# Householder loop of an 8-core graph network kernel: the next row is taken from the product's bank unscaled, and its factors are divided out after the loop

## The chip, the cores and the metric

The kernel runs on the 8 cores of one Trainium2 chip, four on each of two dies, with one launch. The batch of 128 graphs is split, 16 on each core; the 120×120 adjacency matrix is the same for all, and every core computes its eigenvectors for itself. No core waits for another. The metric is device time in microseconds (us) of the slowest core.

## The reference, cut to what matters

```
def reference(x, adj, ...):
    h = relu(layernorm(x))
    x = x + _L0_gnn_ref(h, adj, ...)       # needs the eigenvectors U
    h = relu(layernorm(x))
    return x + _L1_gnn_ref(h, adj, ...)    # no eigenvectors

def _L0_gnn_ref(features, A, ...):
    degv = A.sum(axis=0) + A.sum(axis=1) - diagonal(A)
    dinv = degv ** (-0.5)
    Ln = dinv[:, None] * (diag(degv) - A) * dinv[None, :]
    _, U = eigh(Ln)                         # 120 x 120
    agg = einsum('vn,bvd->bnd', U, features)
    ...                                     # two dense layers, a non-local block
    return einsum('nv,bvd->bnd', U, z) + z
```

The kernel's `eigh` first makes `Ln` tridiagonal with 118 Householder reflections, then finds the eigenvalues and vectors of the tridiagonal matrix and turns them back with the product of the reflections.

## The kernel before, in words

`eigensolver` has three blocks: the Laplacian, the Householder loop, and the search in the tridiagonal matrix; after them come the graphs in pipelined groups. The change touches the second block alone, which runs from about 28 to 356 us of the profiled execution. There each engine has its own program, written out by hand, in which semaphores `hh[...]` order the work: an engine executes its instructions strictly in the order written, and a wait holds all that stands behind it.

The loop has `STEPS` = 118 steps. In step j the row x (`rowx[j % 2]`, the same row in all 120 partitions, of which the columns `rest` = j+1 to 119 are alive, so 119 at first and 2 at the end) is the next row to be eliminated. A step does this:

- VectorE (L337 to L341): the sum of squares `s2` of x (`sq`; an instruction with `accum_out` shows in the trace with a second row, DVE_READ_ACCUMULATOR, that writes the sum out), the diagonal pick `xsum`, and the sign. ScalarE takes the root `norm` (L281). VectorE makes `inv` = 1/norm (L350), `nbeta` (L356), and the reflection's vector in column form, `vcol` (L361), then the two pivots `ab` (L363) and `off` (L365), side by side in `pivot_pair`, and one reciprocal of both (L367).
- GpSimd (POOL in the profile): `alpha` (L223), `xcol` (L225), the row's first element (`v0`, L229), the update of `qt`, the product of the reflections (L217, called as `turn_q` for the step before), and `vcn` (L234).
- TensorE: y = x times the matrix `mat` into the bank `ps_y` (L254, needs `mat` and `xcol`), p = v times `mat` (L258), r = v times `qt` (L263, needs the update of `qt`), a copy of `mat` into the bank `ps_m` (L266), two warming products, the two rank-one products that update the matrix (L270 and L271, need `u_row` and `vn_row`), and three warming products. A warming product (`warm`, L61) multiplies zeros into a bank that nobody reads.
- VectorE again: the inner product `vy` of y and x (`junk_y`, L371), the scalars `cs`, `half`, `vyh`, `nt`, `nh` (L374 to L383), the next row `nxt` = nt·x − ys (L388), `u_row` (L391).
- ScalarE: `ys` = y scaled by 1/off (L289), `vn_row` (L290), the next step's root, then `mat` out of `ps_m` (L295), and `q_add` (L299).

After the loop VectorE gathers the diagonal and the off-diagonal out of the two row tiles and `pivot_pair` (L397 to L399).

## Time and profile before

| | us |
|---|---|
| median of the runs | 881.62 (880.59 to 882.64, 2 runs) |
| the profiled execution's own time | 881.35 |
| its span on core 0, the slowest | 879.3 |
| spans of the other cores | 865.2 to 879.0 |
| mean granted TensorE clock, core 0 | 0.904 of full |

All rows below are of core 0 of this execution; times count from the span's start. Engines: PE is TensorE's products, PEld its weight loads, DVE VectorE, ACT ScalarE, POOL GpSimd. A row of the timeline gives the start and the duration of an instruction. Instructions of one engine overlap in their pipeline, so the distance from one start to the next (called spacing here) can be shorter than the duration. A shape such as 120x61 means 120 partitions with 61 elements each. In brackets stands how long the engine was idle before, and what ended that. Where x2 or x3 stands, several products of a line are merged, and the duration is that from the first start to the last end.

### The profile page before, as it was taken

How to read it: one execution, taken by the hardware profiler on the slowest of the kernel's cores; microseconds unless marked ns; L12 is line 12 of the kernel's file. 1: busy time of each engine (PE TensorE's matmuls, PEld its weight loads, DVE VectorE, ACT ScalarE, POOL GpSimd, SP SyncE). 2: the span in 40 equal slices, each digit the busy share in tenths (PEclk: the TensorE clock that was granted, in tenths of full speed). 3: DMA queues.
4: the chain of work that ended last, by engine and by line, in shares of the span. 5: the costliest groups of instructions: out<-in, count | busy, mean ns of one | idle time of the engine just before them, and what ended most of it. 6: DMA issues, size and time to landing. Idle time of an engine off the chain costs nothing. (4 is left out here: it accounts for less than half of the span.)

```text
span 879.3 us, 15329 instructions; the slowest of 8 cores (865.2 to 879.3 us)
## 1 busy us (share of the span) xinstructions
PE 744.3 (85%) x3862; PEld 526.5 (60%) x3862; DVE 654.5 (74%) x4398; ACT 337.6 (38%) x1065; POOL 208.4 (24%) x712
## 2 busy tenths in 40 slices
PE   0589999999999999375777638889999999999797
PEld 0366666666777777255563514457766776676485
DVE  1599999999999999893999884654467367546515
ACT  0244444444444444344453202333234334333331
POOL 0255555555444444212230100000000000000000
PEclk9999999999999999675868557878999999999999
DMA  8500000000000000010300003000001100300101
GB/s 171 105 2 1 3 2 1 2 1 2 2 3 1 2 1 2 1 48 1 92 5 0 1 4 86 1 0 1 1 1 45 45 1 1 90 1 1 45 1 45
DMA packets 11218, 18.04 MB, mean 21 GB/s; under 512 B 2441, under 2 KB 3075, under 8 KB 11131
## 3 DMA queue, kind: packets, MB, share of 16 engines
q1 hardware_dynamic: 11131, 17.07, 7.9%
q8 instruction: 31, 0.51, 0.2%
q14 instruction: 56, 0.46, 0.2%
HBM read 13.14 MB, written 3.93 MB: 19 GB/s over the span
## 5 line engine op out<-in xcount | busy, mean ns | idle before, releaser
L61 PE MATMUL hh_warm<-idle 128*128 128x256 bf16 x610 | 108.2, 278 | 21.7 <-DVE junk L310 21.7
L61 PEld LDWEIGHTS hh_warm<-idle 128*128 128x128 bf16 x610 | 51.0, 99 | 38.4 <-DVE junk L310 22.0
L671 DVE SCALAR_TENSOR_TENSOR pivot_table<-q_inv,fold_noff,pivot_table 120x12 f32<-120x12 f32 (+1 forms) x354 | 68.7, 236 | 0.0
L289 ACT ACTIVATE y_scaled<-hh_y,off_and_ab_inv 120x119 f32<-120x119 f32 (+58 forms) x118 | 36.7, 311 | 73.9 <-DVE junk_y L371 73.9
L1407 POOL TENSOR_TENSOR rs<-ve,half_power 120x1 f32<-120x1 f32 x16 | 8.8, 548 | 236.8 <-DVE ve L1747 236.8
L270 PE MATMUL hh_matrix<-u_row,vn_row 1*120 1x120 f32 x236 | 54.6, 310 | 9.8 <-DVE u_row L391 6.8
L666 DVE RECIPROCAL q_inv<-pivot_table 120x12 f32<-120x12 f32 (+1 forms) x354 | 59.6, 209 | 0.1
L281 ACT ACTIVATE hh_c_norm<-hh_c_s,half_power 120x1 f32<-120x1 f32 x118 | 34.8, 295 | 60.7 <-DVE junk L337 60.7
L270 PEld LDWEIGHTS hh_matrix<-u_row,vn_row 1*120 1x120 f32 x236 | 33.0, 176 | 40.0 <-DVE u_row L391 40.0
L254 PE MATMUL hh_y<-mat_a,hh_c_xcol 120*120 120x120 f32 x236 | 55.1, 315 | 1.2 <-POOL hh_c_xcol L225 1.2
L217 POOL TENSOR_TENSOR qt<-qt,q_add 120x120 f32<-120x120 f32 x118 | 53.3, 452 | 11.2 <-ACT q_add L299 4.3
L1097 PE MATMUL front_y<-w,front_ht 128*120 128x128 f32 x128 | 31.9, 428 | 18.3 <-ACT front_ht L1075 18.3
L254 PEld LDWEIGHTS hh_y<-mat_a,hh_c_xcol 120*120 120x120 f32 x236 | 33.5, 180 | 19.7 <-ACT mat_a L295 11.9
L266 PE MATMUL hh_matrix<-mat_a,ident 120*120 120x120 f32 x236 | 44.0, 268 | 0.0
L271 PE MATMUL hh_matrix<-vn_row,u_row 1*120 1x120 f32 x236 | 43.4, 263 | 0.0
L299 ACT ACTIVATE q_add<-hh_r,hh_c_vcn 120x120 f32<-120x120 f32 x118 | 41.8, 355 | 0.2
L1097 PEld LDWEIGHTS front_y<-w,front_ht 128*120 128x120 f32 x128 | 27.1, 307 | 23.6 <-ACT front_ht L1075 23.6
L1611 ACT ACTIVATE prob<-bank,nmax 128x256 f32<-128x256 f32 x64 | 29.5, 471 | 29.2 <-DVE nmax L1719 29.1
L295 ACT ACTIVATE mat_a<-hh_matrix 120x118 f32<-120x118 f32 (+58 forms) x118 | 25.9, 220 | 37.7 <-PE hh_matrix L271 37.7
L1643 ACT ACTIVATE z_t<-bank 128x480 f32<-128x480 f32 x32 | 18.0, 576 | 50.1 <-PE bank L1499 24.9
L223 POOL TENSOR_TENSOR hh_c_alpha<-row_even,nudges 120x1 f32<-120x1 f32 x59 | 21.9, 372 | 62.5 <-DVE row_even L388 34.1
L1487 PE MATMUL bank<-prob_t,gt 128*120 128x512 f32 x64 | 32.9, 639 | 2.4 <-issue 1.5
(452 smaller groups left out, 2116.0 us busy)
## 6 DMA issues: line engine op xcount, KB each, us to landing
front_x<-in_x SPq DMA_DIRECT2D x1, 3840.0 KB, 24.7
x<-in_x SPq DMA_DIRECT2D x16, 240.0 KB, 5.3
out<-x SPq DMA_DIRECT2D x16, 240.0 KB, 2.6
raw<-in_L_gnn_W_lang SPq DMA_DIRECT2D x1, 1024.0 KB, 6.8
raw<-in_L_gnn_W_grav SPq DMA_DIRECT2D x1, 1024.0 KB, 6.5
raw<-in_L_gnn_W_O SPq DMA_DIRECT2D x1, 1024.0 KB, 7.3
raw<-in_L_gnn_W_V SPq DMA_DIRECT2D x1, 1024.0 KB, 10.6
w<-in_L_gnn_W SPq DMA_DIRECT2D x2, 256.0 KB, 25.1
```

The source lines that it names most:

```text
L61: nc.tensor.matmul(bank[:, 0:WARM_COLUMNS], idle[:, 0:P], idle[:, 0:WARM_COLUMNS], start=True, stop=True)
L217: G.tensor_tensor(qt[:, :], qt[:, :], q_add[:, :], ALU.subtract).then_inc(hh["qt"], 1)
L254: nc.tensor.matmul(ps_y[0:N, 0:N], c["xcol"][:, 0:1].to_broadcast([N, N]), mat[:, 0:N], start=True, stop=True).then_inc(hh["y"], 1)
L266: nc.tensor.matmul(ps_m[0:N, 0:N], ident[0:N, 0:N], mat[:, 0:N], start=True, stop=False)
L270: nc.tensor.matmul(ps_m[0:N, 0:N], vn_row[:, :], u_row[:, 0:N], start=False, stop=False)
L271: nc.tensor.matmul(ps_m[0:N, 0:N], u_row[:, :], vn_row[:, 0:N], start=False, stop=True).then_inc(hh["upd"], 1)
L281: A(c["norm"][:, :], c["s2"][:, :], ACT.Sqrt, bias=keep.half_power[0:N, 4:5]).then_inc(hh["norm"], 1)
L289: A(ys[:, rest], ps_y[0:N, rest], ACT.Copy, scale=pair_inv[:, 0:1]).then_inc(hh["ys"], 1)
L299: A(q_add[:, :], ps_r[0:N, 0:N], ACT.Copy, scale=c["vcn"][:, 0:1]).then_inc(hh["qm"], 1)
L666: V.reciprocal(qinv[g][:, 0:per], table[:, i - 1, part[g]]).then_inc(s_inv[g], 1)
L671: V.scalar_tensor_tensor(table[:, i, part[g]], qinv[g][:, 0:per], fold_e2[:, i - 1:i], table[:, i, part[g]], ALU.mult, ALU.add).then_inc(s ...
L1097: last = nc.tensor.matmul(front.yb[0:N, 0:HID], htf[:, c, :], w1[:, c, :], start=(c == 0), stop=(c == DC - 1))
```

## The change

The matrix product y is now made with x divided by its norm (`xunit`, one more instruction on GpSimd), and the next row is taken straight from the bank: nxt = gain·x − y, with no division by `off` and no scaled copy `ys`. Each row therefore carries a factor against the true one; after the loop five new instructions on VectorE divide it out (`unscale`). In a step VectorE's `cs`, `half` and `nt` are replaced by `shares` (one instruction, ahead of `junk_y`) and `gain`; `turn` and `s2m` become one instruction of two columns, `ab` and `off` too; the reciprocal has one column. The order at the end of the step changes from `nh`, next row, `u_row` to next row, `nh`, `u_row`. On ScalarE `ys` goes, and `vn_row` waits for the reciprocal and `v0` and no longer for `vy`. On TensorE the copy of `mat` stands ahead of the wait for `qt` and no longer behind it, there are eight warming products before the loop, and three in place of two in the middle of the steps 0 to 31.

```diff
             for j in range(STEPS):          # GpSimd
...
+                pool.wait_ge(hh["inv"], n)
+                pool.wait_ge(hh["xcol"], n)
+                G.tensor_tensor(c["xunit"][:, :], c["xcol"][:, :], inv_row[:, j:j + 1], ALU.mult).then_inc(hh["xunit"], 1)
...
+            warm(8)                         # TensorE
             for j in range(STEPS):
...
-                pe.wait_ge(hh["xcol"], n)
-                nc.tensor.matmul(ps_y[0:N, 0:N], c["xcol"][:, 0:1].to_broadcast([N, N]), mat[:, 0:N],
+                pe.wait_ge(hh["xunit"], n)
+                nc.tensor.matmul(ps_y[0:N, 0:N], c["xunit"][:, 0:1].to_broadcast([N, N]), mat[:, 0:N],
                                  start=True, stop=True).then_inc(hh["y"], 1)
...
+                nc.tensor.matmul(ps_m[0:N, 0:N], ident[0:N, 0:N], mat[:, 0:N], start=True, stop=False)
 
                 if j:
                     pe.wait_ge(hh["qt"], j)
                 nc.tensor.matmul(ps_r[0:N, 0:N], vcols[j % 2][:, 0:1].to_broadcast([N, N]), qt[:, :],
                                  start=True, stop=True).then_inc(hh["r"], 1)
-
-                nc.tensor.matmul(ps_m[0:N, 0:N], ident[0:N, 0:N], mat[:, 0:N], start=True, stop=False)
-                warm(2)
+                warm(WARM_MIDDLE if j >= LONG_ROWS else WARM_MIDDLE + 1)
...
-                act.wait_ge(hh["vy"], n)    # ScalarE
-                A(ys[:, rest], ps_y[0:N, rest], ACT.Copy, scale=pair_inv[:, 0:1]).then_inc(hh["ys"], 1)
-                A(vn_row[:, rest], rowx[j % 2][0:1, rest], ACT.Copy, scale=pair_inv[0:1, 1:2]).then_inc(hh["vn"], 1)
+                act.wait_ge(hh["rcp"], n)
+                act.wait_ge(hh["v0"], n)
+                A(vn_row[:, rest], rowx[j % 2][0:1, rest], ACT.Copy, scale=c["iab"][0:1, 0:1]).then_inc(hh["vn"], 1)
...
-                V.tensor_scalar(c["turn"][:, :], c["mask"][:, :], -2.0, 1.0, ALU.mult, ALU.add)     # VectorE
-                V.scalar_tensor_tensor(c["s2m"][:, :], c["mask"][:, :], HUGE, c["s2"][:, :], ALU.mult, ALU.add)
+                V.scalar_tensor_tensor(parts[:, 1:3], if_masked[:, :], c["mask"][:, 0:1], facts[:, 0:2],
+                                       ALU.mult, ALU.add).then_inc(hh["turn"], 1)
+                dve.wait_ge(hh["inv"], n)
                 dve.wait_ge(hh["nsign"], n)
...
-                V.scalar_tensor_tensor(ab, c["alpha"][:, :], c["nbeta"][:, 0:1], c["s2m"][:, :],
-                                       ALU.mult, ALU.add)
-                V.tensor_tensor(off, c["turn"][:, :], c["nbeta"][:, :], ALU.mult).then_inc(hh["off"], 1)
-                dve.wait_ge(hh["off"], n)
-                V.reciprocal(pair_inv[:, :], pivot_pair[:, :, j]).then_inc(hh["rcp"], 1)
+                dve.wait_ge(hh["turn"], n)
+                V.scalar_tensor_tensor(ab_and_off, parts[:, 0:2], nbeta, parts[:, 2:4], ALU.mult, ALU.add)\
+                    .then_inc(hh["ab"], 1)
+                dve.wait_ge(hh["ab"], n)
+                V.reciprocal(c["iab"][:, :], ab).then_inc(hh["rcp"], 1)
+                dve.wait_ge(hh["rcp"], n)
+                V.tensor_scalar(shares[:, :], facts[:, 2:4], c["iab"][:, 0:1], 0.5, ALU.mult, ALU.mult)\
+                    .then_inc(hh["shares"], 1)
 
                 dve.wait_ge(hh["y"], n)
                 dve.wait_ge(hh["v0"], n)
                 V.scalar_tensor_tensor(junk_y[:, rest], ps_y[0:N, rest], 1.0, x[:, rest], ALU.mult, ALU.mult,
                                        accum_out=c["vy"][:, :]).then_inc(hh["vy"], 1)
...
                 dve.wait_ge(hh["vy"], n)
...
+                V.tensor_tensor(c["gain"][:, :], c["vy"][:, :], c["iab"][:, :], ALU.mult).then_inc(hh["gain"], 1)
+                dve.wait_ge(hh["shares"], n)
+                V.tensor_tensor(c["vyh"][:, :], c["vy"][:, :], shares[:, 0:1], ALU.mult).then_inc(hh["vyh"], 1)
+                dve.wait_ge(hh["gain"], n)
+                V.scalar_tensor_tensor(nxt[:, rest], x[:, rest], c["gain"][:, 0:1], ps_y[0:N, rest],
+                                       ALU.mult, ALU.subtract).then_inc(hh["x"], 1)
                 dve.wait_ge(hh["vyh"], n)
                 dve.wait_ge(hh["p"], n)
...
+                V.scalar_tensor_tensor(c["nh"][:, :], ps_p[0:N, j + 1:j + 2], shares[:, 1:2], c["vyh"][:, :],
                                        ALU.mult, ALU.add).then_inc(hh["nh"], 1)
...
-                dve.wait_ge(hh["ys"], n)
-                dve.wait_ge(hh["nt"], n)
-                V.scalar_tensor_tensor(nxt[:, rest], x[:, rest], c["nt"][:, 0:1], ys[:, rest],
-                                       ALU.mult, ALU.subtract).then_inc(hh["x"], 1)
```

## Rows read from the trace of the kernel before

**Rows 1.** The page's first line.
```profile
span 879.3 us, 15329 instructions; the slowest of 8 cores (865.2 to 879.3 us)
```
**Rows 2.** Busy time by stretch: stretch, length, busy per engine (instructions), granted clock, DMA.
```profile
35.00:48.00 13.00, 11.17 (x73) 7.90 (x73) 12.72 (x105) 5.78 (x20) 6.54 (x21) 1.00 0.01 2
...
200.00:300.00 100.00, 97.54 (x651) 71.01 (x650) 96.90 (x959) 48.05 (x191) 48.94 (x192) 1.00 0.01 2
```
**Rows 3.** Timeline of one middle step, VectorE: start, duration, engine, line, operation.
```profile
200.21 0.22 DVE L371 SCALAR_TENSOR_TENSOR junk_y<-hh_y,row_even 120x61 f32<-120x61 f32 x1
200.35 0.08 DVE L371 DVE_READ_ACCUMULATOR junk_y<-hh_y,row_even 120x1 f32 x1
...
200.68 0.22 DVE L383 SCALAR_TENSOR_TENSOR hh_c_nh<-hh_p,hh_c_half,hh_c_vyh 120x1 f32<-120x1 f32 x1
...
200.83 0.28 DVE L388 SCALAR_TENSOR_TENSOR row_odd<-row_even,hh_c_nt,y_scaled 120x61 f32<-120x61 f32 x1
...
201.03 0.26 DVE L391 SCALAR_TENSOR_TENSOR u_row<-row_even,hh_c_nh,hh_p 1x61 f32<-1x61 f32 x1
...
201.22 0.20 DVE L337 SCALAR_TENSOR_TENSOR junk<-row_odd 120x60 f32<-120x60 f32 x1
...
201.93 0.15 DVE L353 TENSOR_SCALAR hh_c_turn<-hh_c_mask 120x1 f32<-120x1 f32 x1
...
202.06 0.21 DVE L356 SCALAR_TENSOR_TENSOR hh_c_nbeta<-hh_c_s2sign,hh_c_inv,hh_c_nsign 120x1 f32<-120x1 f32 x1
...
202.31 0.24 DVE L361 SCALAR_TENSOR_TENSOR v_column_odd<-ident,hh_c_nbeta,hh_c_xcol 120x1 f32<-120x1 f32 x1
...
202.47 0.21 DVE L363 SCALAR_TENSOR_TENSOR off_and_ab<-hh_c_alpha,hh_c_nbeta,hh_c_s2m 120x1 f32<-120x1 f32 x1
202.60 0.15 DVE L365 TENSOR_TENSOR off_and_ab<-hh_c_turn,hh_c_nbeta 120x1 f32<-120x1 f32 x1
...
202.78 0.17 DVE L367 RECIPROCAL off_and_ab_inv<-off_and_ab 120x2 f32<-120x2 f32 x1
202.87 0.22 DVE L371 SCALAR_TENSOR_TENSOR junk_y<-hh_y,row_odd 120x60 f32<-120x60 f32 x1
```
**Rows 4.** Timeline of the same step: TensorE, ScalarE and GpSimd, and the reciprocal `inv`.
```profile
201.35 0.46 PE L270 MATMUL hh_matrix<-u_row,vn_row 1*120 1x120 f32 x2
...
201.65 0.19 POOL L225 TENSOR_TENSOR hh_c_xcol<-hh_c_xsum,nudges 120x1 f32<-120x1 f32 x1
...
201.79 0.16 DVE L350 RECIPROCAL hh_c_inv<-hh_c_norm 120x1 f32<-120x1 f32 x1
...
202.06 0.22 ACT L295 ACTIVATE mat_a<-hh_matrix 120x60 f32<-120x60 f32 x1 [0.30 <-PE hh_matrix L271]
...
202.33 0.47 PE L254 MATMUL hh_y<-mat_a,hh_c_xcol 120*120 120x120 f32 x2
...
202.60 0.45 POOL L217 TENSOR_TENSOR qt<-qt,q_add 120x120 f32<-120x120 f32 x1
```
**Rows 5.** Timeline, the last step of the loop.
```profile
353.12 0.46 PE L254 MATMUL hh_y<-mat_a,hh_c_xcol 120*120 120x120 f32 x2
...
353.43 0.17 DVE L367 RECIPROCAL off_and_ab_inv<-off_and_ab 120x2 f32<-120x2 f32 x1
353.62 0.16 DVE L371 SCALAR_TENSOR_TENSOR junk_y<-hh_y,row_odd 120x2 f32<-120x2 f32 x1
```
**Rows 6.** Timeline, `off` behind the update of `qt` in the second step; then line L365's instructions.
```profile
37.75 0.44 POOL L217 TENSOR_TENSOR qt<-qt,q_add 120x120 f32<-120x120 f32 x1
37.79 0.42 DVE L365 TENSOR_TENSOR off_and_ab<-hh_c_turn,hh_c_nbeta 120x1 f32<-120x1 f32 x1
...
L365 DVE TENSOR_TENSOR off_and_ab<-hh_c_turn,hh_c_nbeta x118: 146/147/419, 34.8 to 353.2; 120x1 f32<-120x1 f32 x118
```
**Rows 7.** Line L365 among the groups of instructions by line: busy us, mean ns.
```profile
L365 DVE TENSOR_TENSOR off_and_ab<-hh_c_turn,hh_c_nbeta 120x1 f32<-120x1 f32 x118 | 18.7, 159 | 0.0
```
**Rows 8.** Timeline, the end of the loop: the last update of `qt`.
```profile
355.93 0.44 POOL L217 TENSOR_TENSOR qt<-qt,q_add 120x120 f32<-120x120 f32 x1 [1.95 <-ACT q_add L299]
```

More of the change, by code:

```diff
@@ L49 @@
 WARM_COLUMNS = 256
+WARM_MIDDLE, WARM_LATE, LONG_ROWS = 2, 3, 32
 WARM_TAIL, WARM_END, WARM_LAST = 12, 4, 12
@@ L333, in _ @@
                 first = x[:, j + 1:j + 2]
-                off, ab = pivot_pair[:, 0, j:j + 1], pivot_pair[:, 1, j:j + 1]
+                ab, ab_and_off = pivot_pair[:, 0, j:j + 1], pivot_pair[:, :, j]
                 dve.wait_ge(hh["x"], n)
                 V.scalar_tensor_tensor(junk[:, rest], x[:, rest], 1.0, x[:, rest], ALU.mult, ALU.mult,
-                                       accum_out=c["s2"][:, :]).then_inc(hh["sq"], 1)
+                                       accum_out=s2).then_inc(hh["sq"], 1)
                 V.scalar_tensor_tensor(junk_x[:, rest], x[:, rest], 1.0, ident[0:N, rest], ALU.mult, ALU.mult,
```

65 lines of the change are left out of this document (37 added, 28 removed).

## The prediction

> **What bounds the kernel now.** The page's first line and the times come first: the profiled execution took 881.35 us, its span 879.3 [rows 1], so 2 us lie around the span, and it is 0.3 us from the median of 881.62. The sum below is made against 881.35. The change lies in the Householder loop, so next comes the busy time by stretch. In the middle of the loop TensorE is busy for 97.5 us of 100 and VectorE for 96.9 [rows 2]. Both look full, so busy time does not say which of them sets the step; the order of starts within one step does.
>
> In the timeline of a middle step [rows 3] VectorE's line L371 (`junk_y`) starts at 200.21 and again at 202.87: a step takes 2.66 us. I cut it at three starts. From `junk_y` to the next step's sum of squares (L337, 201.22) pass 1.01 us, from there to `vcol` (L361, 202.31) 1.09, and from `vcol` to `junk_y` 0.56. The reader is to see two prices in these rows. A vector instruction with a per-partition scalar that waits for nobody follows its like at once: L365 starts 0.13 after L363. One that waits for the result of the one ahead starts only when that has ended, and 0.03 to 0.04 later: L361 starts 0.25 after L356 (0.21 long), L367 0.18 after L365 (0.15 long). A step is a string of such distances, and VectorE takes them in the order written.
>
> The other candidate is the path over TensorE [rows 4]: `u_row` starts at 201.03, L270 at 201.35, the matrix is copied out from 202.06 to 202.28, y's product runs from 202.33 to 202.80, and `junk_y` starts 0.07 later. VectorE alone would come there at the same time: its reciprocal L367 started at 202.78 and its successor follows 0.09 later. So in the middle of the loop both paths tie. In the last step [rows 5] TensorE's is the longer: the product ends at 353.58, `junk_y` starts at 353.62, and VectorE alone, 0.09 after 353.43, would have been there at 353.52. It has 0.10 to spare there.
>
> **The change part by part, for a middle step.** I set `junk_y` at 0.
>
> *From `junk_y` to the next sum of squares.* The accumulator's row starts 0.14 after `junk_y` and lasts 0.08 [rows 3], so `vy` is there at 0.22, and `gain`, which waits for it, starts at 0.26. It is a TENSOR_TENSOR like L365, 0.15 long, so the next row, which waits for it, starts at 0.26 + 0.15 + 0.04 = 0.45 (before 0.62; here the removal of the scaled copy pays, and `vyh` fits in between). But `nh` now stands behind the long row instruction: the spacing behind a row instruction of 61 elements is 0.20 (L388 to L391), so `nh` starts at 0.65 (before 0.47). `u_row` waits for `nh`, 0.22 + 0.04 later, at 0.91 (before 0.82). Behind `u_row` the spacing is 0.19 (L391 to L337): the sum of squares starts at 1.10 against 1.01. That is +0.09. The next row now reads its second operand from the bank; `u_row` does that in these rows and is no slower than L388, so I put nothing on it.
>
> *From the sum of squares to `vcol`.* `turn` and `s2m` go, and one instruction of two columns with a scalar comes; the two took 0.13 together (L353 at 201.93, L356 at 202.06), as much as the spacing behind one with a scalar. The added wait for `inv` costs nothing: it ends at 201.95 [rows 4], before `nbeta`'s 202.06. Unchanged, 1.09. The root on ScalarE that this stretch waits for starts as before after the sum of squares.
>
> *From `vcol` to `junk_y`.* Before 0.56. After: `ab_and_off` starts 0.16 behind `vcol` like L363. The reciprocal waits for it, 0.21 + 0.04. `shares` waits for the reciprocal, 0.16 + 0.04. `junk_y` stands behind `shares`, an instruction with a scalar, 0.13. The sum is 0.74, that is +0.18. Before, the reciprocal hung on the short L365, and nobody waited for the reciprocal ahead of `junk_y`; `cs` and `half` stood behind `junk_y`, where they filled the time in which `vy` was on its way. The change takes that filler and sets it, with a wait of its own, in front.
>
> Together +0.27 us per step, 2.93 against 2.66. Behind the waiting `shares` stands the whole rest of the step. The bounds: if `junk_y` follows `shares` as closely as it followed L367 (0.09 for 0.13) and the two new waits end some 0.05 earlier in all, +0.18; if the instructions of two columns and the one that reads the bank each take 0.02 more, with nothing saved, +0.32.
>
> *TensorE's path.* y's product now needs `xunit`: `inv` ends at 201.95, GpSimd starts 0.08 later as it does behind `xsum`, and takes 0.19 as L225 does, so it ends at 202.22 and the product could start at 202.27. The matrix lets it start at 202.33 [rows 4], 0.06 later. All of this hangs on VectorE's order in the same step, so with `u_row` at 0.91 the path is 0.91 + (202.87 − 201.03 = 1.84) = 2.75 long. It stays 0.18 below VectorE's 2.93, so `junk_y` waits for VectorE's own order and never for y. The copy of `mat` ahead of the wait for `qt`, the removed `ys` on ScalarE and the earlier `vn_row` lie beside the path; they are worth nothing, and would be worth 0.2 at most (one product pair) where TensorE is late for L270. The third warming product fits: `u_row` comes 0.09 later than before, and one more is about 0.12 by its share of such a row. The eight in front fall into the time in which VectorE makes the first norm; should they not fit, they cost 1 us once.
>
> *What is given back.* In the last steps 0.10 of the 0.27 fall into VectorE's idle time [rows 5]; from no idle time at step 60 to 0.10 at step 117 that is 58 × 0.05 = 2.9 at most, and I take 2. In some steps `off` stood behind the update of `qt` and took 0.42 for 0.15 [rows 6]; over the loop that is 118 × (159 − 147 ns) = 1.4 us [rows 6, 7]. In the new order `ab_and_off` has the place of L363, 0.13 ahead of that update (202.47 against 202.60), so this stall goes. *After the loop* the five new instructions take some 1 to 1.5 us on VectorE from about 354.9, which is the end of its old work; GpSimd's last update ends at 356.37 [rows 8] and sets the end of the block. Cost 0, and 0.5 if the reciprocal over 118 columns is slow.
>
> Sum: 118 × 0.27 = 31.9, less 2, less 1.4: +28.5. 881.35 + 28.5 = 909.9; rounded a little down, since more of the small unknowns shorten than lengthen, 909.
>
> The rule that speaks against this sum is in the Trainium skill, "VectorE: DVE Perf Modes", sections "The DRAIN you can't avoid" and "Rules for kernel authors": a chain of vector instructions costs the same with and without semaphores, so the number of instructions is what to reduce. By it the step, with three instructions fewer, would be shorter. The starts above say otherwise: 0.13 without a wait, 0.25 with one, behind instructions of one form and length. So I count waits.
>
> **The rivals.**
>
> *A, the forecast:* VectorE's order decides, 899 to 918 (118 × 0.18 and 118 × 0.32, less 3.4 and less 1). Chance 0.78.
>
> *B, not slower by what can be told: TensorE's path decides.* If `shares` and its wait vanish behind something that I misread, the step is TensorE's 2.75, which is +0.09 in the middle. In the last steps the copy of `mat` ahead of `qt` gives 0.1 back. At +0.05 a step, 118 × 0.05 = 6: 888. It decides if `vcol` to `junk_y` comes out below 0.56. Against it: three waits in a row that can't overlap. For it: both paths tie before. 0.10.
>
> *C, faster: the number of instructions decides.* Between `junk_y` and `u_row` there are two fewer, at some 0.08 each (L367 to `junk_y` is 0.09). `u_row` comes 0.15 earlier, and TensorE's path, now the bound, shrinks to 2.51: 118 × 0.15 = 18, which gives 864. It needs `nh` and `u_row` to start without the waits that [rows 3] show. 0.05.
>
> *D, slower still: `ab_and_off` falls behind the update of `qt`.* In [rows 6] `off` started 0.04 behind it and lost 0.27. `ab_and_off` is now 0.13 ahead; if the update starts 0.17 earlier against it, each step pays up to 0.27, 32 us in all: 941. Or TensorE's clock: its products get thinner by 2.66/2.93, from 97.5 to 89 in 100. But at the loop's start, with 11.2 us busy of 13, the granted clock was 1.00, the level of 2.4 GHz [rows 2]. 0.07 for both.
>
> The Trainium skill, "SBUF — State Buffer", section "Who interferes with whom", says that of a vector instruction with two SBUF inputs and a GpSimd instruction that reads SBUF, the one that starts first blocks the other wholly. The 0.42 in [rows 6] agrees. By the rule `gain` would also be exposed; it starts after the update has ended (202.60 + 0.45 = 203.05 against 202.87 + 0.27 + 0.26).
>
> **How the numbers follow.** The likeliest is A: 909, its own range 899 to 918. The range for 8 in 10, 892 to 920, holds A and the upper edge of B, and leaves out most of B, C and D. What can be told from no change is about 2%, 17.6 us, so slower begins at 899. Slower: 0.78 of A less 0.04 at its lower edge, and D's 0.07, is 0.81. Within: B and that edge, 0.14. Faster: C, 0.05.
>
> **What would show it.** In the trace after, the distance between starts of `junk_y` is 2.93 near 61 elements. `shares` starts 0.20 behind the reciprocal, and `junk_y` 0.13 behind `shares`. `nh` stands 0.20 behind the next row, `u_row` at 0.91. y's product ends 0.2 before `junk_y` starts. No vector instruction of 120x1 takes 0.4. The granted clock is 1.00 up to the loop's end. The rest of the kernel, some 520 us, moves as a block. The forecast is wrong if `junk_y` waits for y, if the small instructions start without the end of the one that they wait for, or if a part outside the loop changes its granted clock.

## The result and the profile after

| | before | after |
|---|---|---|
| median of the runs of one comparison, us | 882.59 (873.92 to 902.33, 10 runs) | 916.86 (915.54 to 923.38, 11 runs) |
| the profiled execution's own time | 881.35 | 916.86 |
| its span, slowest core | 879.3 (core 0) | 914.8 (core 7) |
| first to last `junk_y` on that core | 35.09 to 353.62 = 318.5 | 35.52 to 386.59 = 351.1 |

The changed kernel takes 1.0424 times as long, with a 95% interval of 1.0383 to 1.0464. The medians differ by 34.3 us, the two profiled executions by 35.5, and the ratio stands for some 37 (34 to 41). In some executions of either kernel the cores of one die show a lower clock and take some per cent longer; the ratios leave those out.

The page's first line and the busy time by stretch of the changed kernel, core 7 (columns as in [rows 2], which they answer to):

```profile
span 914.8 us, 15183 instructions; the slowest of 8 cores (898.3 to 914.8 us)
```
```profile
35.00:48.00 13.00, 10.27 (x74) 7.71 (x72) 12.30 (x90) 4.83 (x16) 5.11 (x24) 1.00 0.00 1
200.00:300.00 100.00, 81.58 (x577) 62.95 (x575) 93.53 (x741) 37.02 (x135) 45.97 (x203) 1.00 0.01 2
```

TensorE fell from 97.5 to 81.6 busy of 100. It used to arrive together with VectorE; now it waits for it. VectorE has 218 instructions fewer in this stretch than in [rows 2], partly because fewer steps fit in. It is busy for 93.5 instead of 96.9, and still each step is longer. Its timeline in one step shows where (start, duration, engine, line, operation; this answers to [rows 3]):

```profile
198.27 0.22 DVE L390 SCALAR_TENSOR_TENSOR junk_y<-hh_y,row_even 120x67 f32<-120x67 f32 x1
...
198.53 0.16 DVE L393 TENSOR_TENSOR hh_c_gain<-hh_c_vy,hh_c_iab 120x1 f32<-120x1 f32 x1
198.61 0.15 DVE L395 TENSOR_TENSOR hh_c_vyh<-hh_c_vy,shares 120x1 f32<-120x1 f32 x1
198.73 0.28 DVE L397 SCALAR_TENSOR_TENSOR row_odd<-row_even,hh_c_gain,hh_y 120x67 f32<-120x67 f32 x1
...
198.93 0.21 DVE L401 SCALAR_TENSOR_TENSOR hh_c_nh<-hh_p,shares,hh_c_vyh 120x1 f32<-120x1 f32 x1
...
199.18 0.27 DVE L404 SCALAR_TENSOR_TENSOR u_row<-row_even,hh_c_nh,hh_p 1x67 f32<-1x67 f32 x1
...
199.38 0.21 DVE L353 SCALAR_TENSOR_TENSOR junk<-row_odd 120x66 f32<-120x66 f32 x1
...
200.04 0.14 DVE L366 TENSOR_TENSOR hh_c_nsign<-one_s_norm_nbeta,hh_c_sign 120x1 f32<-120x1 f32 x1
200.10 0.21 DVE L368 SCALAR_TENSOR_TENSOR alpha_turn_s2m_zero<-if_masked,hh_c_mask,one_s_norm_nbeta 120x2 f32<-120x2 f32 x1
...
200.28 0.22 DVE L372 SCALAR_TENSOR_TENSOR one_s_norm_nbeta<-hh_c_s2sign,norm_inv_row,hh_c_nsign 120x1 f32<-120x1 f32 x1
...
200.54 0.24 DVE L377 SCALAR_TENSOR_TENSOR v_column_odd<-ident,one_s_norm_nbeta,hh_c_xcol 120x1 f32<-120x1 f32 x1
...
200.56 0.47 PE L264 MATMUL hh_y<-mat_a,hh_c_xunit 120*120 120x120 f32 x2
...
200.70 0.21 DVE L380 SCALAR_TENSOR_TENSOR ab_and_off<-alpha_turn_s2m_zero,one_s_norm_nbeta 120x2 f32<-120x2 f32 x1
...
200.83 0.44 POOL L223 TENSOR_TENSOR qt<-qt,q_add 120x120 f32<-120x120 f32 x1
...
200.95 0.16 DVE L383 RECIPROCAL hh_c_iab<-ab_and_off 120x1 f32<-120x1 f32 x1
201.15 0.23 DVE L385 TENSOR_SCALAR shares<-one_s_norm_nbeta,hh_c_iab 120x2 f32<-120x2 f32 x1
201.28 0.22 DVE L390 SCALAR_TENSOR_TENSOR junk_y<-hh_y,row_odd 120x66 f32<-120x66 f32 x1
```

Cut at the forecast's three starts, the step is 1.11 (`junk_y` 198.27 to the sum of squares 199.38), 1.16 (to `vcol`, 200.54) and 0.74 (to `junk_y`, 201.28), 3.01 in all. This is a step of 67 elements, and [rows 3] are of 61, so the two can't be set side by side: longer rows take longer. Before, the steps next to this size (68 and 66 elements) are cut 1.03, 1.10 and 0.56, 2.69 in all. At the size of [rows 3] the changed kernel's neighbouring steps (62 and 60 elements) are cut 1.09, 1.15 and 0.74 and 1.08, 1.15 and 0.75, 2.98 in all, against 1.01 + 1.09 + 0.56 = 2.66. At either size the step is 0.32 longer, where +0.27 was forecast: +0.08, +0.06 and +0.18. (The changed kernel's step of 61 elements itself takes 3.60: VectorE stands still for 0.33 with nothing that the profile shows to wait for, and then the pivots meet the update of `qt` and take 0.47.) y's product of the step above ends at 200.56 + 0.47 = 201.03, and `junk_y` starts 0.25 later, 0.13 behind `shares`: it waits for VectorE's own order, not for y.

The extra time is not the same all along. Cut into three parts of 39 steps each, the loop took 112.8, 105.2 and 100.5 us before and 123.1, 117.6 and 110.3 after: +0.26, +0.32 and +0.25 per step. In the last step the distance between two starts of `junk_y` grew from 2.54 to 2.74. The whole loop grew by 32.5 us. Of the other 3.0 in the spans, 0.4 lie ahead of the first `junk_y` and 2.5 behind the last. The new end of the loop is in the timeline (in brackets the idle time before, and what ended it), and answers to [rows 8]:

```profile
386.59 0.15 DVE L390 SCALAR_TENSOR_TENSOR junk_y<-hh_y,row_odd 120x2 f32<-120x2 f32 x1
...
388.07 0.87 DVE L416 RECIPROCAL unscale<-unscale 120x118 f32<-120x118 f32 x1
...
388.90 0.44 POOL L223 TENSOR_TENSOR qt<-qt,q_add 120x120 f32<-120x120 f32 x1 [2.15 <-ACT q_add L309]
```

The reciprocal of 118 columns takes 0.87, and the next block's first instruction comes 3.37 behind the last `junk_y` against 3.08 before: 0.3 us. The remaining 2 us lie behind that; where is not shown. There the cores of both kernels fall into two groups. From the last `junk_y` to the end some take about 511 us and others 526 to 528, at different granted clocks (stretch 600 to 640, core 7, then core 4 of the changed kernel):

```profile
600.00:640.00 40.00, 35.94 (x121) 22.86 (x120) 21.69 (x51) 14.22 (x37) 1.64 (x3) 0.76 0.00 1
```
```profile
600.00:640.00 40.00, 36.63 (x156) 26.24 (x155) 22.75 (x53) 17.62 (x49) 1.64 (x3) 0.96 0.00 1
```

Which core falls into which group varies from run to run. In the changed kernel's runs the slowest core was always of the long group. The kernel before has runs of both kinds: some of 880 us and more, and others, all cores in the short group, of about 870 to 875. The experiments' ratios are each against runs of the kernel before on the same chip, and those are nearly all of the short kind (medians of 873.5 to 873.7; 884.09 for experiment 10). So the ratios of experiments 1 to 3, whose slowest cores are of the long group, hold some 8 us that belong to the groups and not to the edit, and can't be set beside the 1.0424. The argument goes by the loop's length in the trace; the times are a second witness only between forms whose slowest core is of the same group.

### The profile page after: what moved, and what is told of

It is laid out like the page before. It is cut to its first block and busy times, and to the rows that moved or that the text cites. A ratio compares the mean times of both kernels' runs of the same rounds, so it can differ in the third digit from the quotient of the medians.

```text
span 914.8 us, 15183 instructions; the slowest of 8 cores (898.3 to 914.8 us)
## 1 busy us (share of the span) xinstructions
PE 728.7 (80%) x3902; PEld 529.7 (58%) x3902; DVE 678.0 (74%) x4054; ACT 315.4 (34%) x947; POOL 206.1 (23%) x830
## 5 line engine op out<-in xcount | busy, mean ns | idle before, releaser
L62 PE MATMUL hh_warm<-idle 128*128 128x256 bf16 x650 | 113.7, 279 | 21.0 <-DVE junk L326 21.0
L280 PE MATMUL hh_matrix<-u_row,vn_row 1*120 1x120 f32 x236 | 51.2, 296 | 65.2 <-DVE u_row L404 65.2
L291 ACT ACTIVATE one_s_norm_nbeta<-one_s_norm_nbeta,half_power 120x1 f32<-120x1 f32 x118 | 34.8, 294 | 137.7 <-DVE junk L353 137.7
L62 PEld LDWEIGHTS hh_warm<-idle 128*128 128x128 bf16 x650 | 55.3, 100 | 38.6 <-DVE junk L326 21.3
L264 PE MATMUL hh_y<-mat_a,hh_c_xunit 120*120 120x120 f32 x236 | 55.0, 314 | 0.4 <-POOL hh_c_xunit L235 0.4
L264 PEld LDWEIGHTS hh_y<-mat_a,hh_c_xunit 120*120 120x120 f32 x236 | 33.5, 180 | 19.0 <-ACT mat_a L305 11.9
L231 POOL TENSOR_TENSOR hh_c_xcol<-hh_c_xsum,nudges 120x1 f32<-120x1 f32 x118 | 22.3, 189 | 61.2 <-DVE junk_x L355 61.2
L271 PEld LDWEIGHTS hh_matrix<-mat_a,ident 120*120 120x120 f32 x236 | 33.9, 184 | 0.0
```

The costliest lines, as they stand in the source:

```text
L62: nc.tensor.matmul(bank[:, 0:WARM_COLUMNS], idle[:, 0:P], idle[:, 0:WARM_COLUMNS], start=True, stop=True)
L264: nc.tensor.matmul(ps_y[0:N, 0:N], c["xunit"][:, 0:1].to_broadcast([N, N]), mat[:, 0:N], start=True, stop=True).then_inc(hh["y"], 1)
L271: nc.tensor.matmul(ps_m[0:N, 0:N], ident[0:N, 0:N], mat[:, 0:N], start=True, stop=False)
L280: nc.tensor.matmul(ps_m[0:N, 0:N], vn_row[:, :], u_row[:, 0:N], start=False, stop=False)
```

## The experiments

"Loop" is the time from the first to the last `junk_y` of the slowest core (318.5 before, 351.1 after), "step" its distance between two starts at 60 to 63 elements (2.66 or 2.67 before, 2.98 to 3.00 after).

**1. `shares` behind `junk_y`.** The changed kernel with one instruction moved.

```diff
-                dve.wait_ge(hh["rcp"], n)
-                V.tensor_scalar(shares[:, :], ...).then_inc(hh["shares"], 1)
                 dve.wait_ge(hh["y"], n)
                 dve.wait_ge(hh["v0"], n)
                 V.scalar_tensor_tensor(junk_y[:, rest], ...).then_inc(hh["vy"], 1)
+                dve.wait_ge(hh["rcp"], n)
+                V.tensor_scalar(shares[:, :], ...).then_inc(hh["shares"], 1)
```

> The changed kernel with `shares` and its wait for the reciprocal moved from ahead of `junk_y` to right behind it. Theory W (VectorE's order and its waits set the step): from `vcol` to `junk_y` 0.74 us falls to 0.50 (0.16 + 0.25 + 0.09); behind `junk_y`, `vyh` now waits for `shares` (0.14 + 0.23 + 0.04), which delays the next row by about 0.03. A step near 61 elements takes 2.79 in place of 3.00, the loop (first to last `junk_y`) about 327 us in place of 351, the kernel about 893. TensorE's path, 2.77, must then be nearly the bound: y's product ends just before `junk_y`. Rival N (the number of instructions, or the path over TensorE, sets the step): no instruction less and the same products, so 3.00 a step and 917.

Measured: 894.66 us, ratio 1.0219 (1.0171 to 1.0267), loop 329.3, step 2.80. The timeline:

```profile
199.53 0.22 DVE L387 SCALAR_TENSOR_TENSOR junk_y<-hh_y,row_even 120x63 f32<-120x63 f32 x1
...
201.83 0.47 PE L264 MATMUL hh_y<-mat_a,hh_c_xunit 120*120 120x120 f32 x2
...
202.22 0.16 DVE L383 RECIPROCAL hh_c_iab<-ab_and_off 120x1 f32<-120x1 f32 x1
202.33 0.22 DVE L387 SCALAR_TENSOR_TENSOR junk_y<-hh_y,row_odd 120x62 f32<-120x62 f32 x1
```

`shares` and its wait ahead of `junk_y` cost 0.20 per step (3.00 at this size in the changed kernel), and in their absence the product of y is the last to come: it ends at 202.30, `junk_y` starts at 202.33. That is rival B's step of about 2.75, reached once `shares` is out of the way.

**2. `nh` ahead of the next row.** The changed kernel with the order `vyh`, `gain`, `nh`, next row, `u_row`.

```diff
-                V.tensor_tensor(c["gain"][:, :], ...)
                 dve.wait_ge(hh["shares"], n)
                 V.tensor_tensor(c["vyh"][:, :], ...)
-                dve.wait_ge(hh["gain"], n)
-                V.scalar_tensor_tensor(nxt[:, rest], ...)
+                V.tensor_tensor(c["gain"][:, :], ...)
                 dve.wait_ge(hh["vyh"], n)
                 dve.wait_ge(hh["p"], n)
                 V.scalar_tensor_tensor(c["nh"][:, :], ...)
+                dve.wait_ge(hh["gain"], n)
+                V.scalar_tensor_tensor(nxt[:, rest], ...)
```

> The changed kernel with the order of before at the end of the step: `vyh`, `gain`, `nh`, next row, `u_row`. Theory W: `vyh` at 0.26 behind `junk_y`, `nh` at 0.45, the next row at 0.58, `u_row` at 0.78 in place of 0.92, the next sum of squares at 0.97 in place of 1.10: 2.87 a step, the loop about 336 us, the kernel about 902. If the order costs nothing (rival N): 3.00 and 917.

Measured: 903.16 us, ratio 1.0324 (1.0266 to 1.0383), loop 338.2, step 2.87. The timeline:

```profile
204.55 0.22 DVE L390 SCALAR_TENSOR_TENSOR junk_y<-hh_y,row_even 120x63 f32<-120x63 f32 x1
...
205.00 0.22 DVE L398 SCALAR_TENSOR_TENSOR hh_c_nh<-hh_p,shares,hh_c_vyh 120x1 f32<-120x1 f32 x1
...
205.33 0.26 DVE L404 SCALAR_TENSOR_TENSOR u_row<-row_even,hh_c_nh,hh_p 1x63 f32<-1x63 f32 x1
205.52 0.20 DVE L353 SCALAR_TENSOR_TENSOR junk<-row_odd 120x62 f32<-120x62 f32 x1
```

From `junk_y` to the sum of squares it takes 0.97 in place of 1.10, the changed kernel's at this size. The long row instruction now covers `nh`'s result, and nobody waits. The changed kernel puts `nh` behind it, where `u_row` waits for it uncovered.

**3. Without the wait for `inv`.** The changed kernel with one wait of `nbeta` fewer (`nsign`, which it still waits for, stands behind `inv` on the same engine).

```diff
                 dve.wait_ge(hh["inv"], n)
-                dve.wait_ge(hh["inv"], n)
                 dve.wait_ge(hh["nsign"], n)
```

> The changed kernel without the wait of `nbeta` for `inv`, which the wait for `nsign`, a later instruction of the same engine, covers. What is asked: why from the merged `turn`/`s2m` instruction to `nbeta` pass 0.18 us, where 0.13 was forecast. If the second wait costs 0.05: 0.13 there, 2.95 a step, the kernel about 911. If the merged instruction of two columns holds its successor: 0.18 stays, 917.

Measured: 908.34 us, ratio 1.0383 (1.0335 to 1.0431), loop 344.1, step 2.94. In the timeline `nbeta` follows the merged instruction after 0.13; in the changed kernel it was 0.18 (200.10 to 200.28 above):

```profile
209.06 0.21 DVE L368 SCALAR_TENSOR_TENSOR alpha_turn_s2m_zero<-if_masked,hh_c_mask,one_s_norm_nbeta 120x2 f32<-120x2 f32 x1
209.19 0.21 DVE L371 SCALAR_TENSOR_TENSOR one_s_norm_nbeta<-hh_c_s2sign,norm_inv_row,hh_c_nsign 120x1 f32<-120x1 f32 x1
```

`inv` was never the last to come: in the changed kernel it ends at 200.12 and `nsign` at 200.18. Yet with both waits `nbeta` starts 0.10 behind the end of `nsign`, and with the wait for `nsign` alone 0.04 behind it (209.15 to 209.19). The wait for `inv` cost 0.05 to 0.06 per step, 7.0 us over the loop. By these rows `inv` ends only 0.02 behind the start of the merged instruction ahead of `nbeta`, so it isn't shown that the semaphore already stood at its value when VectorE came to the wait.

**4. Two plain instructions in place of the merged one, both waits kept.**

```diff
-                V.scalar_tensor_tensor(parts[:, 1:3], if_masked[:, :], c["mask"][:, 0:1], facts[:, 0:2], ...)
+                V.tensor_scalar(parts[:, 1:2], c["mask"][:, :], -2.0, 1.0, ALU.mult, ALU.add)
+                V.scalar_tensor_tensor(parts[:, 2:3], c["mask"][:, :], HUGE, s2, ...)
```

> The changed kernel with `turn` and `s2m` as two instructions again, both waits of `nbeta` kept. If the merged instruction holds its successor by 0.05: the two take 0.13 up to `nbeta`, 2.95 a step, about 911. If the second wait costs: `nbeta` still starts 0.18 behind where it could, no change, 917. By the number of instructions (one more) it would be slower, about 925.

Measured: 913.29 us, ratio 1.0427 (1.0322 to 1.0532), loop 357.3, step 3.00.

```profile
88.00:92.00 4.00, 4.00 (x19) 3.12 (x19) 3.03 (x23) 1.05 (x4) 1.34 (x6) 0.50 0.01 4
91.50 0.26 DVE L390 SCALAR_TENSOR_TENSOR junk_y<-hh_y,row_odd 120x102 f32<-120x102 f32 x1 [0.80 <-PE hh_y L264]
...
201.49 0.14 DVE L366 TENSOR_TENSOR hh_c_nsign<-one_s_norm_nbeta,hh_c_sign 120x1 f32<-120x1 f32 x1
...
201.74 0.22 DVE L372 SCALAR_TENSOR_TENSOR one_s_norm_nbeta<-hh_c_s2sign,norm_inv_row,hh_c_nsign 120x1 f32<-120x1 f32 x1
```

From `nsign` to `nbeta` it takes 0.25, in the changed kernel 200.28 − 200.04 = 0.24. The merged instruction is not what is slow; with experiment 3, the wait is. The loop is 6 us longer than the changed kernel's for another reason. Twice, from about 84 to 98 us and again near 148, this core's granted clock fell to 0.50, the level of 1.2 GHz, and `junk_y` then waited for y (the first two rows); that is some 4 us, and the rest are single pauses at a clock of 1.00. TensorE's program is that of the changed kernel, and so is the length of a step; in the stretch before the clock fell, 77 to 84 us, TensorE was busy for 5.4 of 7 us. So the changed kernel, whose eight cores all stood at 1.00 for the whole loop in the profiled execution, is not safe from this.

**5. The kernel before with its filler moved ahead.** `cs` and `half` and their wait go from behind `junk_y` to ahead of it.

```diff
+                dve.wait_ge(hh["rcp"], n)
+                V.tensor_tensor(c["cs"][:, :], ...)
+                V.scalar_tensor_tensor(c["half"][:, :], ...)
                 dve.wait_ge(hh["y"], n)
                 dve.wait_ge(hh["v0"], n)
                 V.scalar_tensor_tensor(junk_y[:, rest], ...)
-                dve.wait_ge(hh["rcp"], n)
-                V.tensor_tensor(c["cs"][:, :], ...)
-                V.scalar_tensor_tensor(c["half"][:, :], ...)
```

> The kernel before, with `cs` and `half` and their wait for the reciprocal moved from behind `junk_y` to ahead of it, nothing else. It does to the old kernel what `shares` does to the changed one. Theory W: from the reciprocal to `junk_y` 0.20 + 0.07 + 0.07 = 0.34 us in place of 0.09; behind `junk_y` nothing is won, since `vyh` waits for `vy` anyway. A step near 61 elements takes 2.90 in place of 2.66, the loop about 344 us in place of 318.5, the kernel some 25 us longer. Rival N (number of instructions, or the path over TensorE): 2.66, no change.

Measured: 898.53 us, ratio 1.0272 (1.022 to 1.0325), loop 347.0, step 2.91. The timeline:

```profile
213.57 0.17 DVE L367 RECIPROCAL off_and_ab_inv<-off_and_ab 120x2 f32<-120x2 f32 x1
...
213.92 0.21 DVE L374 SCALAR_TENSOR_TENSOR junk_y<-hh_y,row_odd 120x62 f32<-120x62 f32 x1
```

The same mistake can be made in the old kernel with three lines moved and nothing computed otherwise: reciprocal to `junk_y` 0.35 for 0.09, +0.25 per step. Some 2 of the loop's 28.5 us are not of this kind: the first five steps took 3.69 to 4.00 at a granted clock of 0.57 in 35 to 48 us.

**6. The kernel before with the copy of `mat` ahead of the wait for `qt`.**

```diff
+                nc.tensor.matmul(ps_m[0:N, 0:N], ident[0:N, 0:N], mat[:, 0:N], start=True, stop=False)
                 if j:
                     pe.wait_ge(hh["qt"], j)
                 nc.tensor.matmul(ps_r[0:N, 0:N], ...)
-                nc.tensor.matmul(ps_m[0:N, 0:N], ident[0:N, 0:N], mat[:, 0:N], start=True, stop=False)
                 warm(2)
```

> The kernel before, with TensorE's copy of the matrix moved ahead of the wait for `qt`, nothing else. In the middle of the loop VectorE and TensorE tie, so nothing; in the last 30 to 40 steps, where the copy stood between the late `qt` and L270, a step falls from 2.53 by up to 0.10 (VectorE's own order is 2.43). The loop 316 to 317 us in place of 318.5; too little to tell by the time. If TensorE's path alone set the step in the middle as well: still nothing there, since it waits for `u_row`.

Measured: 873.57 us against 873.52, ratio 0.9994 (0.9968 to 1.0021), loop 320.0. The last steps take 2.48 in place of 2.54, but steps 4 and 5 took 3.50 and 3.86 at a granted clock of 0.87 in 35 to 48 us. No gain can be told.

**7. A lean form of the changed kernel.** No `shares`: half the norm is made between the pivots and the reciprocal, `half` behind `junk_y`, `nh` stands ahead of the next row, and `nbeta` waits for `nsign` alone.

```diff
-                dve.wait_ge(hh["inv"], n)
...
+                V.tensor_scalar(c["hnorm"][:, :], norm, 0.5, None, ALU.mult)
                 dve.wait_ge(hh["ab"], n)
                 V.reciprocal(c["iab"][:, :], ab).then_inc(hh["rcp"], 1)
-                dve.wait_ge(hh["rcp"], n)
-                V.tensor_scalar(shares[:, :], ...)
...
+                dve.wait_ge(hh["rcp"], n)
+                V.scalar_tensor_tensor(c["half"][:, :], c["iab"][:, :], 0.5, nbeta, ALU.mult, ALU.mult)
                 dve.wait_ge(hh["vy"], n)
+                V.scalar_tensor_tensor(c["vyh"][:, :], c["vy"][:, :], c["iab"][:, 0:1], c["hnorm"][:, :], ...)
```

> The changed kernel with every wait taken off VectorE's order that the theory names: no `shares`, but half of the norm (`hnorm`) between the pivots and the reciprocal, where VectorE waits anyway, and `half` behind `junk_y`; then `vyh`, `gain`, `nh`, next row, `u_row`; `nbeta` waits for `nsign` alone. Theory W: from `vcol` to `junk_y` 0.50, `u_row` 0.84 behind `junk_y`, the next sum of squares at 1.03, VectorE's order 2.62 in the middle; TensorE's path 0.84 + 1.84 = 2.68 is now the longer. A step near 61 elements takes 2.68, the loop about 316 us, the kernel within 5 us of the one before, the merits of the change and its costs cancelled. Rival N: one instruction fewer than in the changed kernel, 905 or more.

Measured: 868.60 us (868.11 to 869.98, 10 runs), ratio 0.9944 (0.9919 to 0.9968), loop 317.8, step 2.71 in the middle.

```profile
194.77 0.22 DVE L387 SCALAR_TENSOR_TENSOR junk_y<-hh_y,row_even 120x63 f32<-120x63 f32 x1
...
196.98 0.47 PE L264 MATMUL hh_y<-mat_a,hh_c_xunit 120*120 120x120 f32 x2
...
197.48 0.22 DVE L387 SCALAR_TENSOR_TENSOR junk_y<-hh_y,row_odd 120x62 f32<-120x62 f32 x1
```

The product ends at 197.45 and `junk_y` starts 0.03 later: TensorE's path sets this step, 0.05 longer than before in the middle of the loop and 0.06 shorter at its end (2.48 for 2.54). So the idea of the change costs nothing once its small instructions stand in covered places, and this kernel is the one whose interval lies below 1. The loop is only 0.7 shorter in the trace than that of core 0 before, but core 0 is not the core to compare with. In all ten runs of this form every core is of the short group and the slowest span is 866.0 to 867.9. In the runs of the kernel before that are of the short kind the slowest span is mostly 871 to 872.5, and the profiled execution before has two such cores, 3 and 5: spans of 871.9, a granted clock of 0.59 in 35 to 48 us, the last `junk_y` at 359.1 and 359.2. In this form all eight cores have 1.00 there, and the last `junk_y` comes at 353.7 on the slowest. The 5 us are the loop's start at the lower clock. Which of the warming products prevents it is not shown; no run takes them out of this form (see experiment 11 for the changed kernel).

**8. The lean form with the update as three rank-one products,** to shorten that path: p is copied out by ScalarE and multiplied with `vn_row` early, and only the third product waits for `u_row`, which is now 2·`nh`·x without p.

```diff
+                nc.tensor.matmul(ps_m[0:N, 0:N], vn_row[:, :], p_row[:, 0:N], start=False, stop=False)
+                nc.tensor.matmul(ps_m[0:N, 0:N], p_row[:, :], vn_row[:, 0:N], start=False, stop=False)
                 pe.wait_ge(hh["u"], n)
-                nc.tensor.matmul(ps_m[0:N, 0:N], vn_row[:, :], u_row[:, 0:N], start=False, stop=False)
-                nc.tensor.matmul(ps_m[0:N, 0:N], u_row[:, :], vn_row[:, 0:N], start=False, stop=True)
+                nc.tensor.matmul(ps_m[0:N, 0:N], vn_row[:, :], u_row[:, 0:N], start=False, stop=True)
```

> As the kernel with the lean order, but the update of the matrix is written as three rank-one products, two of them of p and v, which don't wait for `nh`: ScalarE copies p's row (from another partition of the bank), TensorE runs these two as soon as it is there, and behind `u_row`, now 2 nh times x, only one product is left. `nh` is made on one partition. TensorE's path from `u_row` to the next `junk_y` falls from 1.84 to about 1.6, so VectorE's order is the bound again: 2.60 near 61 elements, the loop 303 to 309 us, 10 us less than before. If it stays at 2.66 or above, TensorE or ScalarE is late with the two early products.

Measured: 875.15 us in the profiled execution and 876.87 in another; two more took 918.96 and 922.18, and no ratio was formed; loop 324.5, step 2.86. The timeline, and the pivots' line over all steps (minimum, median, maximum in ns):

```profile
202.96 0.47 DVE L384 SCALAR_TENSOR_TENSOR ab_and_off<-alpha_turn_s2m_zero,one_s_norm_nbeta 120x2 f32<-120x2 f32 x1
202.98 0.44 POOL L223 TENSOR_TENSOR qt<-qt,q_add 120x120 f32<-120x120 f32 x1
```
```profile
L384 DVE SCALAR_TENSOR_TENSOR ab_and_off<-alpha_turn_s2m_zero,one_s_norm_nbeta x118: 208/473/489, 35.2 to 359.5; 120x2 f32<-120x2 f32 x118
```

This is rival D's mechanism: the update of `qt` comes earlier against `ab_and_off`, and the pivots take 0.47 for 0.21 in most steps. The forecast of this run, 303 to 309 us, missed it.

**9. The same, with the update of `qt` told to start behind the pivots,** r moved behind the last product, and fewer warming products (2 or 3, and 1).

```diff
+                    pool.wait_ge(hh["ab"], n)
                     turn_q(j - 1)
...
-                if j:
-                    pe.wait_ge(hh["qt"], j)
-                nc.tensor.matmul(ps_r[0:N, 0:N], ...)
                 warm(WARM_MIDDLE if j >= LONG_ROWS else WARM_MIDDLE + 1)
...
-                warm(WARM_LATE)
+                if j:
+                    pe.wait_ge(hh["qt"], j)
+                nc.tensor.matmul(ps_r[0:N, 0:N], ...)
+                warm(1)
```

> The kernel with the three products, in which the update of `qt` on GpSimd now also waits for the two pivots (`ab`), and TensorE makes r behind the last product, for it needs that update. Theory P (the pivots' instruction took 0.47 in place of 0.21 because GpSimd's update, now early, started within 0.04 of it and both read SBUF): the pivots take 0.21 in every step, a step near 61 elements 2.60 in place of 2.86, the loop 303 to 309 us, the kernel 8 to 12 us below the one before. Rival: the 0.47 belongs to the two-column instruction itself or to the products; then the steps stay at 2.86 and the loop at 324.

Measured: 1024.52 us, ratio 1.1735 (1.1714 to 1.1757), loop 473.5, about 4.0 per step. Here too 303 to 309 us of loop were expected. The middle of the loop by stretch shows what came instead:

```profile
200.00:300.00 100.00, 100.00 (x426) 82.03 (x426) 66.17 (x575) 33.26 (x126) 35.67 (x150) 0.50 0.00 1
```

The granted clock is 0.67 in 35 to 48 and 0.50, the level of 1.2 GHz, from there to the end of the loop. TensorE shows as busy for all of 100 us with 426 instructions where the changed kernel had 577 in 81.6. Experiment 10 asks whether the missing warming products are the cause.

**10. The same with 4 or 5 warming products in the middle.**

> The kernel with the update of `qt` behind the pivots again, but with four warming products in the middle of a step (five in the steps 0 to 31) in place of two (three), so that TensorE has as many products in a step as the kernel with three products had, whose granted clock stayed at 1.00. What is asked: was it the missing work alone that took the clock to 0.50? If so, the clock stays at 1.00, the pivots take 0.21, a step near 61 elements takes 2.60, the loop 303 to 309 us, and the kernel is 8 to 12 us faster than the one before. If the order of the products lowers the clock whatever their number: again 4.0 us a step and over 1000 us.

Measured: 882.74 us against 884.09, ratio 0.9986 (0.991 to 1.0062), loop 317.1, step 2.67, clock 1.00. The pivots' line over all steps, and one place of the timeline:

```profile
L384 DVE SCALAR_TENSOR_TENSOR ab_and_off<-alpha_turn_s2m_zero,one_s_norm_nbeta x118: 208/209/217, 35.9 to 352.9; 120x2 f32<-120x2 f32 x118
```
```profile
191.57 0.44 POOL L223 TENSOR_TENSOR qt<-qt,q_add 120x120 f32<-120x120 f32 x1 [0.23 <-DVE ab_and_off L384]
191.80 0.23 DVE L395 SCALAR_TENSOR_TENSOR hh_c_half<-hh_c_iab,one_s_norm_nbeta 120x1 f32<-120x1 f32 x1
```

More warming products and nothing else bring the clock back from 0.50 to 1.00, so their lack was the cause in experiment 9. The wait frees the pivots in every step, but now `half`, with two SBUF inputs too, starts within the update and takes 0.25 (the median of its 118) for 0.15. The step is 2.67 and not the 2.60 expected; nothing is won over experiment 7.

**11. The changed kernel with TensorE's old program.** The copy of `mat` behind r, two warming products in the middle, none ahead of the loop.

```diff
-            warm(8)
...
-                nc.tensor.matmul(ps_m[0:N, 0:N], ident[0:N, 0:N], mat[:, 0:N], start=True, stop=False)
                 if j:
...
-                warm(WARM_MIDDLE if j >= LONG_ROWS else WARM_MIDDLE + 1)
+                nc.tensor.matmul(ps_m[0:N, 0:N], ident[0:N, 0:N], mat[:, 0:N], start=True, stop=False)
+                warm(2)
```

> The changed kernel with TensorE's program in its old form: the copy of the matrix behind r, two warming products in the middle of every step, none of the eight in front. Theory W: TensorE's path is 0.2 shorter than VectorE's order, so none of this is on the path: the loop 351 us, 917. If the warming holds the clock: the granted clock in the first steps falls below 1.00 and the loop gets longer. If the copy ahead is worth its 0.2 a step: 0.2 x 118, about 24 us longer.

Measured: 904.64 us (904.11 to 916.02), ratio 1.0386 (1.0316 to 1.0456), loop 354.3. The loop's start by stretch:

```profile
35.00:48.00 13.00, 12.18 (x59) 9.82 (x59) 10.88 (x76) 3.74 (x13) 4.32 (x20) 0.55 0.00 0
```

From about the sixth step on the loop is that of the changed kernel (parts of 39 steps 126.3, 117.7, 110.4). Only the first steps are longer, 3.79 to 3.86 for 3.24, at a granted clock of 0.55. So the warming is worth 3.2 us of loop here, if the moved copy has no part in it; the run takes both out together. The execution is shorter all the same because all its cores are in the 511 us group behind the loop.

**12. The kernel before with the added wait for `inv` alone.**

```diff
-                V.reciprocal(c["inv"][:, :], c["norm"][:, :])
+                V.reciprocal(c["inv"][:, :], c["norm"][:, :]).then_inc(hh["inv"], 1)
...
+                dve.wait_ge(hh["inv"], n)
                 dve.wait_ge(hh["nsign"], n)
```

> The kernel before, with a wait for `inv` added ahead of `nbeta`'s wait for `nsign`, nothing else. `inv` has ended by then. If a second wait in front of an instruction costs 0.05 to 0.07 us when it is reached just before it is met, as the changed kernel without it showed: from `s2m` to `nbeta` 0.12 in place of 0.07, the loop 324 to 326 us in place of 318.5. If a met wait is free: 318.5.

Measured: 908.58 us, ratio 1.0405 (1.0386 to 1.0424), loop 357.3, step 3.00: 38.8 us of loop where 5.5 to 7.5 were expected. The timeline, and the line of `off` over all steps:

```profile
218.41 0.15 DVE L354 SCALAR_TENSOR_TENSOR hh_c_s2m<-hh_c_mask,hh_c_s 120x1 f32<-120x1 f32 x1
218.54 0.22 DVE L357 SCALAR_TENSOR_TENSOR hh_c_nbeta<-hh_c_s2sign,hh_c_inv,hh_c_nsign 120x1 f32<-120x1 f32 x1
...
219.02 0.46 POOL L217 TENSOR_TENSOR qt<-qt,q_add 120x120 f32<-120x120 f32 x1
219.09 0.40 DVE L366 TENSOR_TENSOR off_and_ab<-hh_c_turn,hh_c_nbeta 120x1 f32<-120x1 f32 x1
```
```profile
L366 DVE TENSOR_TENSOR off_and_ab<-hh_c_turn,hh_c_nbeta x118: 145/399/402, 36.2 to 393.2; 120x1 f32<-120x1 f32 x118
```

`s2m` to `nbeta` is 0.13. In the kernel before `turn`, `s2m` and `nbeta` all start within 0.13 [rows 3], of which `s2m` to `nbeta` is 0.07. So the wait costs 0.06, as in experiment 3. It pushes `off` from ahead of the update of `qt` to 0.07 behind it, and there it takes 0.40 in nearly every step. Together that is some 0.3 per step, from one wait for an instruction that ends before the one waited for anyway (`inv` at 218.37, `nsign` at 218.43). Some 2 of the 38.8 us belong to the first six steps, which took 3.69 to 3.86 at a granted clock of 0.60 in 35 to 48 us.

## Why the prediction was right and wrong, by its steps

- **VectorE's order decides, not TensorE's path.** Right. `junk_y` starts 0.25 behind the end of y's product where 0.2 was forecast; experiment 1 takes `shares` away and finds TensorE's step, 2.80 for the forecast's 2.75.
- **`junk_y` to the sum of squares, +0.09.** Right: +0.08, 1.08 to 1.09 for 1.10. In the step shown `gain` starts at 0.26, the next row at 0.46, `nh` at 0.66 and `u_row` at 0.91, at the forecast places. Experiment 2 undoes it and regains 14 us.
- **`vcol` to `junk_y`, +0.18.** Right: 0.74, made of 0.16, 0.25, 0.20 and 0.13 as forecast. Experiment 1 takes it out of the new kernel, and experiment 5 puts the like into the old one.
- **The sum of squares to `vcol`, "The added wait for `inv` costs nothing … Unchanged, 1.09".** Wrong, and the term that made the sum too small: it is 1.15, +0.06 per step and some 7 us over the loop. Experiments 3 and 4 give 0.05 to 0.06 to the wait and nothing to the merged instruction, and experiment 12 shows the same 0.06 in the old kernel. The forecast put the term at nothing because `inv` ends before `nbeta`'s start. That is so, and the wait costs 0.06 all the same.
- **What is given back, 3.4 us.** A little too small. The step's +0.32 over 117 distances would be 37.4 and the loop grew by 32.5, so 4.9 came back. The last step gives back 0.12 where 0.10 was forecast. It comes where the forecast put it: before, `vcol` to `junk_y` takes 0.67 there and not 0.56, since `junk_y` waits for y. At long rows the step grew by 0.29 to 0.30 only, which was not forecast. Of `off`'s stalls behind the update 1.4 were expected; the pivots are blocked in few steps only, as the line over all steps shows:

```profile
L380 DVE SCALAR_TENSOR_TENSOR ab_and_off<-alpha_turn_s2m_zero,one_s_norm_nbeta x118: 207/209/473, 34.9 to 386.0; 120x2 f32<-120x2 f32 x118
```

- **Outside the loop, 0.** 0.3 of it is the slow reciprocal (0.87), within the 0.5 that was allowed. Another 0.4 ahead of the loop and 2 us behind it are not explained.
- **The warming.** The forecast gave it no gain. For the slowest core of each profiled execution that holds, at 1.00 in both [rows 2]. But it was read from that core alone. Core 3 of the same execution before stood at the lower level for most of the loop's start (stretch 35 to 48, granted 0.59):

```profile
35.00:48.00 13.00, 12.00 (x57) 9.54 (x58) 10.43 (x92) 4.46 (x17) 5.27 (x18) 0.59 0.00 1
```

  Its last `junk_y` comes at 359.1, 5.5 us behind core 0's, and it was only not the slowest because it was in the shorter group behind the loop. In the changed kernel all eight cores are at 1.00 there, with last `junk_y` at 386.4 to 387.9. Experiment 11, without the warming, loses 3.2 us there.
- **The sum.** +28.5 was forecast and the spans differ by 35.5: the loop +32.5 for +28.5, and 3.0 outside of it for 0. In the loop the wait for `inv` adds some 7, `junk_y` to the sum of squares takes 1 away, and what came back beyond the forecast 1.5; that leaves the +4 to within the rounding of the rows. The median of 916.86 lies inside the range of 892 to 920 and the forecast's own 899 to 918, but this says little. The step's +0.32 is the forecast's upper bound, which was reached by another road: the bound allowed for slower two-column and bank-reading instructions, and these cost nothing. By the ratio, 1.0424 times the comparison's 882.59 is 920.0, the range's upper edge.
- **The rivals.** B and C did not come. D, the pivots behind the update, did not come in most steps of this kernel, but experiments 8 and 12 show it at its forecast price of 0.27 per step, with a margin of hundredths of a microsecond. The other half of D, the clock, came in experiment 9, from thinner TensorE work than the change made, and for some 4 us in experiment 4, with TensorE's program as the change made it.

The rule weighed in the forecast, of the Trainium skill, "VectorE: DVE Perf Modes", sections "The DRAIN you can't avoid" and "Rules for kernel authors" (a chain costs the same with and without semaphores, so reduce the number of instructions), does not hold in these runs. Experiments 1 and 2 have exactly the changed kernel's instructions and waits in another order and are 22 and 14 us shorter; experiment 3 has one wait fewer and is 7 us shorter in the loop; experiment 12 is the kernel before with one wait more, and its loop is 39 us longer, most of it by the stall that the wait leads to.

## What to carry to other kernels

In a chain of small vector instructions count the distances between starts, and ask of each instruction whether the one ahead of it covers its wait. An instruction that waits for its neighbour belongs behind another that is on the way anyway, and a product that others need early (`nh`, `half`) ahead of the long row instruction and not behind. A wait for an instruction whose later neighbour on the same engine is waited for anyway is worth leaving out. Before a few hundredths are added to such a chain, look at what each instruction will then run beside on GpSimd, and read the clock on every core, not on the slowest alone.
